# Field sums over 32 partitions in four row groups, and products of 1024 tokens in one instruction

**Profile.** The page is one execution under the profiler, slowest core; times in us unless marked ns, Lnnn a source line. Parts: engine busy times, 40 slices in busy tenths (PEclk is TensorE's granted clock), DMA queues, the critical chain, the costliest instruction groups (busy, mean ns, idle before and its releaser), DMA issues.

```text
span 464.7 us, 12885 instructions
## 1 busy us (share of the span) xinstructions
PE 423.3 (91%) x5266; PEld 312.0 (67%) x5266; DVE 368.3 (79%) x617; ACT 261.4 (56%) x534; POOL 292.0 (63%) x272
## 2 busy tenths in 40 slices
PE   1765988998999999997999999999799899999997
PEld 1544455666777777767777677768677577778787
DVE  4997899999778959869677968897696977879431
ACT  3814046773666656652666647663566657663651
POOL 5777777788777788777777887778777730000000
PEclk9997799999999999997999999999899999999999
DMA  8943776665455655553355554666255554555000
GB/s 247 403 89 107 201 197 176 191 200 152 119 167 167 175 163 141 170 175 97 106 166 166 163 174 121 175 169 182 62 150 174 151 156 130 152 161 170 2 1 0
DMA packets 32633, 70.52 MB, mean 152 GB/s; under 512 B 10888, under 2 KB 16976, under 8 KB 32448
## 3 DMA queue, kind: packets, MB, share of 16 engines
q1 hardware_dynamic: 22864, 64.45, 44.7%
q0 software_dynamic: 8576, 4.41, 5.8%
q10 hardware_dynamic: 1136, 0.86, 0.7%
HBM read 13.44 MB, written 0.00 MB: 29 GB/s over the span
## 4 chain that ended last, share of the span: by engine, by line
POOL 55%; PE 21%; issue 17%; DMA 2%; DVE 2%; ACT 2%; SPq 1%; DVEq 0%
POOL x L380 55%; PE acc L444 8%; PE gram L461 4%; PE misc L472 3%; PE fresh L430 2%; DVE prod L920 1%; DMA arrays<-xt 1%; PE misc L503 1%; SPq L359 1%; PE misc L493 1%; PE misc L495 1%; PE misc L482 1%; DVE tok L889 1%; DMA ids<-in_ids 1%; ACT tok L630 1%
## 5 line engine op out<-in xcount | busy, mean ns | idle before, releaser
L380 POOL DMA_INDIRECT x<-in_tbl,ids x268 | 291.8, 1089 | 84.7 <-issue 81.4
L444 PE MATMUL acc<-prod,w_pair 117*32 117x256 f32 (+1 forms) x3584 | 205.6, 384 | 8.1 <-DVE prod L920 6.8
L444 PEld LDWEIGHTS acc<-prod,w_pair 117*32 117x32 f32 (+1 forms) x3584 | 112.9, 111 | 92.2 <-issue 14.9
L920 DVE TENSOR_TENSOR prod<-arrays 117x512 f32<-117x512 f32 x192 | 123.7, 683 | 20.6 <-DMA arrays<-xt 20.6
L920 DVE TENSOR_TENSOR prod<-xt,arrays 117x512 f32<-117x512 f32 x192 | 124.4, 687 | 12.3 <-DMA arrays<-xt 11.9
L461 PE MATMUL gram<-x_apart,tok 128*103 128x156 f32 x512 | 74.7, 299 | 0.1
L461 PEld LDWEIGHTS gram<-x_apart,tok 128*103 128x103 f32 x512 | 68.4, 170 | 3.3 <-issue 3.3
L670 ACT ACTIVATE m_sum<-gram 64x640 f32<-64x640 f32 (+1 forms) x62 | 42.3, 683 | 43.6 <-PE gram L461 38.5
L675 ACT ACTIVATE g_sum<-gram 32x384 f32<-32x384 f32 (+2 forms) x155 | 63.2, 408 | 1.8
L642 ACT ACTIVATE x_apart<-tok 32x312 f32<-32x312 f32 x128 | 60.0, 469 | 1.9
L653 ACT ACTIVATE xt<-fresh 117x512 f32<-117x512 f32 x64 | 34.8, 594 | 46.1 <-PE fresh L430 44.8
(11 more groups left out here) (76 smaller groups left out, 217.9 us busy)
## 6 DMA issues: line engine op xcount, KB each, us to landing
arrays<-xt SPq DMA_DIRECT2D x288, 156.0 KB
left<-xt SPq DMA_DIRECT2D x64, 156.0 KB
x<-in_tbl,ids POOLq DMA_INDIRECT x268, 2.4
prod<-in_head_tables SPq DMA_DIRECT2D x4, 512.0 KB, 7.7
prod<-in_head_ids SPq DMA_DIRECT2D x3, 512.0 KB, 8.4
w_layer<-in_w_layer SPq DMA_DIRECT2D x1, 1280.0 KB, 15.4
kept_ids<-in_kept_ids ACTq DMA_DIRECT2D x6, 128.0 KB
prod<-in_head_ids SPq DMA_DIRECT2D x2, 256.0 KB, 5.6
```

The source lines that it names most:

```text
L380: pool.indirect_dma_start(out=x[:, part % RING, i, :], out_offset=None, in_=ap[f"tbl_{f}"], in_offset=bass.IndirectOffsetOnAxis(ap=ids[:, ...
L444: last = nc.tensor.matmul(acc[s * D:(s + 1) * D, half * ACC:(half + 1) * ACC], w_pair[0:rows, k, half * HH:(half + 1) * HH], by_s[:, s, :, :],
L920: nc.vector.tensor_tensor(prod[0:rows, quarter % 2, k, lo:hi], operands[0][:, lo:hi], operands[1][:, lo:hi], ALU.mult).then_inc(prod_ready ...
```

**Timings so far.**

- median of 3 runs: 465.6 us (459.73 to 466.23)
- profiled execution, its own time: 466.8 us
- its span in the profile: 464.7 us
- mean granted TensorE clock: 0.974
- PE busy: 423.3 us (91%), 5266 instructions
- PE weight loads busy: 312.0 us (67%), 5266
- DVE busy: 368.3 us (79%), 617
- ACT busy: 261.4 us (56%), 534
- POOL busy: 292.0 us (63%), 272
- chain that ended last: POOL 55%, PE 21%, issue 17%

**Task.**

```python
e = jnp.stack([tbl_f[ids[:, f]] for f in range(39)], axis=1)      # (1024, 39, 32)
conv1 = einsum('bid,bjd,ijk->bkd', e, e, W1)                      # k = 128
hidden1, final1 = conv1[:, :64, :], conv1[:, 64:, :]
conv2 = einsum('bid,bjd,ijk->bkd', e, hidden1, W2)                # k = 128
z = sum(concatenate([final1, conv2], axis=1), axis=2)             # (1024, 192)
h = concatenate([z, dense_ctx], axis=1)                           # (1024, 208)
h = maximum(h @ W_top1 + b_top1, 0); h = maximum(h @ W_top2 + b_top2, 0)
y = h @ W_top3
```

**Modification.** It has two parts. The gram sums are computed for one sample at a time, over the 32 partitions that hold it: four matmuls, each of 39 columns and on its own row group, into four PSUM banks, in place of one of 156 columns over 128 partitions. `x_apart`, its memset and its copies (`set_apart`) go, the order of the sums in PSUM changes, and the copies that take them out read them in the new order; the two halves `g` of a quarter become one, at the kernel's end too. And VectorE forms a product of 1024 tokens in one instruction in place of two of 512.

```diff
-            def gram_sums(quarter, g):
+            def gram_sums(quarter):
                 t, q = divmod(quarter, QUARTERS)
                 pe.wait_ge(hidden_turned, quarter + 1)
-                pe.wait_ge(apart_ready, quarter + 1)
 ...
-                for u in range(QUAD):
-                    last = nc.tensor.matmul(gram[0:GR, 2 * g + u // 2, (u % 2) * QUAD * GI:(u % 2 + 1) * QUAD * GI],
-                                            tok[:, t % 2, q * STEP + g * QUAD + u, 0:GR],
-                                            x_apart[:, quarter % 2, g * QUAD + u, :], start=True, stop=True)
-                last.then_inc(gram_done[g], 1)
+                for u in range(STEP):
+                    for of in range(QUAD):
+                        rows = tok[of * D:(of + 1) * D, t % 2, q * STEP + u, :]
+                        last = nc.tensor.matmul(gram[0:GR, of, u * GI:(u + 1) * GI], rows[:, 0:GR], rows[:, HALF:GR],
+                                                start=True, stop=True)
+                last.then_inc(gram_done, 1)
 ...
-            def set_apart(quarter):
 ...
-                for s in range(QUAD):
-                    last = nc.scalar.activation(
-                        x_apart[s * D:(s + 1) * D, quarter % 2, :, s * GI:(s + 1) * GI],
-                        tok[s * D:(s + 1) * D, t % 2, q * STEP:(q + 1) * STEP, HALF:GR], copy)
-                last.then_inc(apart_ready, 1)
 ...
             def keep_sums(quarter):
-                act.wait_ge(gram_done[0], quarter + 1)
-                act.wait_ge(gram_done[1], quarter + 1)
+                act.wait_ge(gram_done, quarter + 1)
 ...
-                src = gram[:, :, 0:2 * QUAD * GI].rearrange("p h (b i) -> p i h b", i=GI)
+                src = gram[:, :, 0:STEP * GI].rearrange("p s (r i) -> p i r s", i=GI)
 ...
-                    nc.scalar.activation(to.rearrange("p m (h b) -> p m h b", h=4),
+                    nc.scalar.activation(to.rearrange("p m (r s) -> p m r s", s=QUAD),
                                          src[0:HALF, half * HM:half * HM + fields, :, :], copy)
 ...
-                for g in range(2):
-                    lo, hi = g * GT, (g + 1) * GT
-                    nc.vector.tensor_tensor(prod[0:rows, quarter % 2, k, lo:hi], operands[0][:, lo:hi],
-                                            operands[1][:, lo:hi], ALU.mult).then_inc(prod_ready[k], 1)
+                nc.vector.tensor_tensor(prod[0:rows, quarter % 2, k, :], operands[0], operands[1], ALU.mult)\
+                  .then_inc(prod_ready[k], 1)
 ...
-            nc.vector.memset(x_apart[:, :, :, :], 0.0).then_inc(zeroed, 1)
 ...
-            for g in range(2):
-                dve.wait_ge(gram_done[g], end)
 ...
+            dve.wait_ge(gram_done, end)
```

More of the change, by code:

```diff
@@ L174, in build @@
         kept_picked = sb("kept_picked", [P, 2 * EACH * D])
-        x_apart = sb("x_apart", [P, 2, STEP, QUAD * GI])
         xt = sb("xt", [KX, 2, 2 * GT])
@@ L273, in build @@
         fields_copied = sem("fields_copied")
-        apart_ready = sem("apart_ready")
         xtr_done = sem("xtr_done")
@@ L280, in build @@
         hidden_turned = sem("hidden_turned")
-        gram_done = [sem("gram_done_a"), sem("gram_done_b")]
+        gram_done = sem("gram_done")
         sums_kept = sem("sums_kept")
@@ L357, in build_arrays @@
                     if quarter >= ROOMS[a]:
-                        sp.wait_ge(prod_ready[LAST_USE[a]], 2 * (quarter - ROOMS[a] + 1))
+                        sp.wait_ge(prod_ready[LAST_USE[a]], quarter - ROOMS[a] + 1)
                     sp.dma_start(room_of(a, quarter)[row:row + rows, :], xt[field:field + rows, quarter % 2, :])\
@@ L439, in hidden @@
                 rows = ROWS_OF[k]
-                pe.wait_ge(prod_ready[k], 2 * quarter + 2)
+                pe.wait_ge(prod_ready[k], quarter + 1)
                 by_s = prod[0:rows, quarter % 2, k, :].rearrange("p (r s d) -> p s r d", s=QUAD, d=D)
@@ L459, in gram_sums @@
                     pe.wait_ge(sums_kept, quarter)
-                for u in range(QUAD):
-                    last = nc.tensor.matmul(gram[0:GR, 2 * g + u // 2, (u % 2) * QUAD * GI:(u % 2 + 1) * QUAD * GI],
-                                            tok[:, t % 2, q * STEP + g * QUAD + u, 0:GR],
-                                            x_apart[:, quarter % 2, g * QUAD + u, :], start=True, stop=True)
-                last.then_inc(gram_done[g], 1)
+                for u in range(STEP):
[4 more added lines that the diff above has]
+                last.then_inc(gram_done, 1)
             def layer2_z2(t):
-                pe.wait_ge(sums_kept, QUARTERS * (t + 1) + (1 if t == TILES - 1 else 0))
+                pe.wait_ge(sums_kept, QUARTERS * (t + 1))
                 if t == 0:
@@ L530, in _ @@
                     if quarter == end - 1 and k == FIRST - 1:
-                        gram_sums(quarter - 1, 0)
-                        gram_sums(quarter - 1, 1)
+                        gram_sums(quarter - 1)
                 if quarter + 2 < end:
@@ L578, in _ @@
             tower3(TILES - 2)
-            gram_sums(end - 1, 0)
-            gram_sums(end - 1, 1)
+            gram_sums(end - 1)
             keep_warm(4)
             layer2_z2(TILES - 1)
-            pe.wait_ge(last_kept, 2)
+            pe.wait_ge(last_kept, 1)
             layer2_z1(TILES - 1, last_z1)
@@ L650, in keep_transposes @@
                     if quarter >= 2:
-                        act.wait_ge(prod_ready[LAST_USE[0]], 2 * (quarter - 1))
+                        act.wait_ge(prod_ready[LAST_USE[0]], quarter - 1)
                     nc.scalar.activation(xt[:, quarter % 2, g * GT:(g + 1) * GT], fresh[g][0:KX, :], copy)\
@@ L674, in keep_sums, with keep_last_m_sums @@
                     to = g_sum[part:part + rows, slot:slot + hi - lo, at:at + 2 * GB]
-                    last = nc.scalar.activation(to.rearrange("p m (h b) -> p m h b", h=4),
+                    last = nc.scalar.activation(to.rearrange("p m (r s) -> p m r s", s=QUAD),
                                                 src[HALF + row:HALF + row + rows, lo:hi, :, :], copy)
                 last.then_inc(sums_kept, 1)
[L679 to L683, removed]
+            def keep_last_m_sums():
+                act.wait_ge(gram_done, end)
+                src = gram[0:HALF, :, 0:STEP * GI].rearrange("p s (r i) -> p i r s", i=GI)
+                at = (QUARTERS - 1) * 2 * GB
                 for half, fields in enumerate(IN_HALF):
-                    to = m_sum[half * HALF:(half + 1) * HALF, 0:fields, at:at + GB]
-                    last = nc.scalar.activation(to.rearrange("p m (h b) -> p m h b", h=2),
-                                                src[0:HALF, half * HM:half * HM + fields, :, :], copy)
+                    to = m_sum[half * HALF:(half + 1) * HALF, 0:fields, at:at + 2 * GB]
+                    last = nc.scalar.activation(to.rearrange("p m (r s) -> p m r s", s=QUAD),
+                                                src[:, half * HM:half * HM + fields, :, :], copy)
                 last.then_inc(sums_kept, 1)
@@ L749, in _ @@
                     keep_sums(quarter - 2)
-                set_apart(quarter)
                 if t + 1 < TILES and q == 2:
@@ L769, in _ @@
             store_y(TILES - 2)
-            keep_last_m_sums(0)
-            keep_last_m_sums(1)
+            keep_last_m_sums()
             act.wait_ge(last_z2_done, 1)
@@ L885, in turn_fields @@
                 if t >= 2:
-                    dve.wait_ge(gram_done[1], QUARTERS * (t - 1))
+                    dve.wait_ge(gram_done, QUARTERS * (t - 1))
                 to = tok[:, t % 2, :, HALF + c * PART:HALF + (c + 1) * PART]
@@ L982, in _ @@
             turn_hidden(end - 1)
-            for g in range(2):
-                dve.wait_ge(gram_done[g], end)
[L985 to L992, removed]
+            dve.wait_ge(gram_done, end)
+            src = gram[:, :, 0:STEP * GI].rearrange("p s (r i) -> p i r s", i=GI)
+            at = (QUARTERS - 1) * 2 * GB
+            for lo, hi, row, part, slot in BLOCKS:
+                rows = min(GQ, NF - row)
+                to = g_sum[part:part + rows, slot:slot + hi - lo, at:at + 2 * GB]
+                last = nc.vector.tensor_copy(to.rearrange("p m (r s) -> p m r s", s=QUAD),
+                                             src[HALF + row:HALF + row + rows, lo:hi, :, :])
+            last.then_inc(last_kept, 1)
             dve.wait_ge(last_z1_odd, 1)
```

**Forecast.** Two close bounds: GpSimd's gathers until about 376 us, then about 85 us set by TensorE's queue. Less 1.9 us of copies, plus half a microsecond at the end, TensorE unchanged: about 463 us, range 451 to 500.

**Effect.** The changed kernel takes 506.39 us (median of 4 runs, 501.82 to 507.65) where the kernel before takes 464.82 us (4 runs, 459.73 to 466.23). The ratio is 1.09, with a 95% interval of 1.081 to 1.099. The profiled execution took 501.82 us, the lowest of the four, and its span is 500.0 us, against a span of 464.7 us before. The profiles therefore have 35.3 us of the 41.6 us between the medians to account for.

The account below looks back on a forecast made before the run.

Parts of the forecast that it names:

- the gather stream: GpSimd: 268 gathers at a mean of 1089 ns plus about 0.3 us of issue each, without a pause until about 376 us.
- VectorE time that is not on the late chain: VectorE: the fixed part of 224 products goes, claimed to lie off the late chain; no size in us given.
- The strongest way to a slower time: Gram sums: four groups' weight loads take turns, 5.5 us a quarter, time about 540 us; no chance of its own given.
- that price: TensorE weight loads: about 0.83 ns a column, so 86 ns for a load of 103 columns.
- The 2.2 us: TensorE: a quarter's gram sums in four row groups take about 2.2 us, so no change on TensorE.
- the 85 us: Kernel's end: about 85 us remain after the last gather, in which TensorE's queue sets the end.
- 64 pairs at 57 ns: Gram sums paced by issue: near 57 ns a load and matmul pair at worst, given as 3.5 us a quarter.
- 13 us on each of eight tiles: If the groups' weight loads take turns: 13 us on each tile and 23 us on the tail, about 540 us.
- one set of copies: ScalarE, just ahead of the last tile's field copies: one set of copies leaves the chain, some 1.9 us.
- half a microsecond back at the end: Kernel's end: half a microsecond is given back, since all sums must be done before the first copy.
- "slower": Chance of 0.35 that the changed kernel is slower, beside 0.24 faster and 0.41 within 2%.

**Why the prediction was wrong.**

The prediction held the gather stream to be fixed: GpSimd "issues gathers without a pause until about 376 us", 268 at a mean of 1089 ns, and the products' new form was "VectorE time that is not on the late chain". That is the step that failed. The main cause of the slowdown, from 464.82 to 506.39 us, is that two 512-token products became one of 1024. VectorE needs 21.9 us less in all, but while a product reads its two arrays from SBUF, a gather on GpSimd that has just started can't go on. With longer products a held gather waits longer, and more of them are held (115 for more than 50 ns, in place of 53): the mean went from 1089 to 1244 ns, 41.7 us in all, and the stream of gathers sets when each tile's fields arrive. With the 1024-token products alone put into the kernel before, it took 509.95 us with gathers of 1257 ns; with the 512-token products put back into the changed kernel, it took 454.2 us with gathers of 1058 ns; and with instructions as long that read one SBUF operand in place of two (the multiplication left out), the gathers took 945 ns on average and the kernel 439.48 us, in one run.

The mean of 1089 ns should have been the warning. The trace of the kernel before has, for duration in ns min/median/max:

```profile
L380 POOL DMA_INDIRECT x<-in_tbl,ids x268: 940/944/5172, 3.8 to 376.0; - x134
```

209 of the 268 take about 0.94 us. A duration with such a floor and such a tail points at a wait inside the instruction, so look at what else runs then. The view of the costliest groups puts it down as busy time of GpSimd, and the chain of waits as POOL: neither names VectorE, because no semaphore is involved. Six executions were profiled: the two kernels, the two kernels with the other length of product, the changed kernel with pieces of 256, and the one with one operand. Sorting their gathers by the instruction that VectorE had in progress when they started (at least 30 ns in, more than 130 ns left) gives it away:

```
VectorE was running                              gathers   median took   took 1 us or more
product or sum, both inputs in SBUF                458       1314 ns          434
one-input scalar operation, SBUF to SBUF            15       1037 ns           14
product with one input in PSUM                      51        944 ns            2
reduction, one SBUF input                          233        944 ns            3
transpose out of SBUF                               89        945 ns           11
transpose out of PSUM                               52        944 ns            1
nothing (idle)                                     343        944 ns            2
```

The other 367 of the 1608 gathers started nearer to an edge of an instruction. Two SBUF inputs aren't the only thing that holds a gather: the one-input scalar operations did too, and why 11 gathers beside transposes took long was not followed up. In 426 of the 458 the gather took what was left of the product plus 0.82 us, within 30 ns. The Trainium skill, SBUF — State Buffer, section "SBUF: two separate sides", says that VectorE and GpSimd share a pair of ports under an exclusive lock, which a VectorE operation takes when it runs in a 2-port mode or, against a GpSimd operation that reads SBUF, when it has two SBUF inputs. The gather here has its row numbers (`ids`) in SBUF, and the traces agree for the two inputs, by the 458 gathers above and by the run with one operand. The same section has the instruction that comes second blocked fully. Here the block is lopsided: a 512-token product that started within 12 ns of a gather took 722 ns in place of 678, so VectorE lost some 45 ns to a gather of 944.

Read from the traces, that also tells why 512 was the better length. A gather and its issue take 1.245 us; two products of 512 with 45 ns lost take about 1.25 as well, so the engines fall into step, and in the kernel before 92 of the 268 gathers start within 12 ns of the start of a product, and most of those aren't held. Products of 1024 start 1.13 us apart. A held gather ends 0.82 us after its product and the next is issued 0.30 us later, some 70 ns inside another product, of which 1.14 us are left: so 39 gathers of the changed kernel took 2.0 us, 1.0 us more than they need. This is only partly tested. With each product in four instructions of 256 the kernel took 492.78 us, with gathers of 1198 ns; most of that loss (54.2 of 68.2 us over the floor) came from 21 gathers that were passed over by several products in a row. What lets a gather be passed over was not isolated.

The strongest way to a slower time that the prediction saw, about 540 us, was another mechanism: that the weight loads of the four row groups take turns, 64 times 86 ns or 5.5 us a quarter. That didn't happen. A quarter's 64 loads and 64 matmuls fit in 1.59 us, 25 ns a pair, where one load was priced at 86 ns; so the loads of different groups overlap, if that price is near right. The Trainium skill, TensorEngine Tiling (Array Packing), "Key Properties", has it that tiles of the array can load weights and multiply in parallel, and this trace agrees, with its 25 ns a pair. The 2.2 us that the prediction took for a quarter's gram sums, "no change on TensorE", was a second step that missed: 1.59 us stand for 2.12 before. Three smaller pieces of its working don't come out either: 87.8 us remain after the last gather, and the 85 us are what remains after the last turn of the fields; 64 pairs at 57 ns are 3.65 us and not 3.5, and 13 us on each of eight tiles with 23 us on the tail don't add up to the 75 us between 465 and 540.

The tail moved the way that was forecast, and further. The prediction took off 1.9 us for one set of copies, gave half a microsecond back at the end, and left TensorE as it was: 1.4 us less. From the last turn of the fields to the end it is 78.6 us in place of 84.5, which is 5.9 us less. The transposes start 2.1 us sooner after the turn, since the copies are gone, and 0.5 us come back at the end (two copies of 0.70 and 0.68 us in place of 0.43 and 0.42), both as forecast. The seven gram sums take 11.2 us in place of 15.6, and these 4.4 us are what the prediction had put at nothing. With 512-token products put back and the row groups kept, the kernel took 0.984 of the time before, interval 0.971 to 0.997; its tail was 80.4 us, 4.1 less than before, so of that small gain only about 4 us are shown to be the row groups' own.

The chances gave "slower" 0.35, for a reason that wasn't the one; the range ended at 500 us, below the 506.39 us measured.

**What to carry to other kernels.**

Where GpSimd issues gathers on the path that sets the end, a VectorE instruction with two SBUF inputs is paid for twice: by its own time and by the gathers that it holds, so compare the mean of the gathers with their minimum before lengthening it. Fewer and longer instructions save VectorE its fixed cost, and can cost another engine more: the merged products alone took 18.1 us off VectorE's busy time and put 45.1 us on GpSimd's. The best length isn't the shortest either: here 512 beat both 1024 and 256. Row groups can be taken for small contractions where four independent ones exist. Instructions could be merged in the part of a kernel in which no gather runs, which no run here tried.

**What the runs showed of the hardware that was not expected.**

- A gather's wait is to the end of the VectorE instruction plus 0.82 us, which leaves about 0.12 us of its 0.944 us ahead of the wait.
- Shorter instructions back to back aren't kinder: with pieces of 256 two gathers took 8.4 and 8.7 us, passed over by more than twenty products each.
- A reduction of 1024 elements with one SBUF input (1205 ns) and a product with one input in PSUM held gathers hardly ever; one-input scalar operations from SBUF to SBUF, most of them of 256 elements, held 14 of 15.
- 32-row weight loads of 103 columns in four row groups ran at 25 ns for each load and matmul pair, and cost 1.59 us a quarter where 16 loads over 128 rows, with matmuls of four times the columns, had cost 2.12.
